# Residual added by TensorE with an identity product and written back by ScalarE, and output products split by tile between gate products

### Which function is being tuned?

```python
# x: (32, 256, 128), DIM_INNER = 192
x1 = layernorm(x)
hg = einsum('bsd,ed->bse', x1, W_hg) + b_hg          # W_hg: (384, 128)
hidden, gate = split(hg, 2, axis=-1)
# in linear form, per channel along the sequence:
#   a = sigmoid(-gate);  v = sigmoid(gate) * g(hidden)
#   h_t = a_t * h_{t-1} + v_t                          # 256 steps, from h0
y = einsum('bse,ed->bsd', h, W_out.T) + b_out         # 192 -> 128
x = x + y                                             # the residual of the change
x = x + attention_and_experts(layernorm(x))
```

### What does the change do?

PE now begins the output bank with the residual: an identity product (`ident` as weights, `X` as the moving fp32 data, 512 columns) for each half of an octet, with the output products added on top. ACT copies the bank to `X` (`residual`) in place of DVE's `add_y`. The output products are issued tile by tile (`y_piece`), each of the four after one half (hidden or gate) of the products of units `3j+4` and `3j+5`. The copy of octet `j` stands on ACT after the sigmoids of unit `3j+6`, and those of the last two octets after all the sigmoids.

```diff
@@ block.scalar
+            def residual(j):
+                act.wait_ge(y_done, j + 1)
+                for h in range(2):
+                    copy(tiles(X, 2 * j + h), bank[6 - 2 * (j % 2) + h][:, :].rearrange("p (n d) -> p n d", d=D))\
+                        .then_inc(x1_ready, 1)
+
             for u in range(NCH * NO):
                 gates(u)
+                if u % NCH == 0 and u > NCH:
+                    residual(u // NCH - 2)
+            residual(NO - 2)
+            residual(NO - 1)
@@ block.vector
-            def add_y(j):
-                dve.wait_ge(y_done, j + 1)
-                for h in range(2):
-                    x = tiles(X, 2 * j + h)
-                    V.tensor_tensor(x, bank[6 - 2 * (j % 2) + h][:, :].rearrange("p (n d) -> p n d", d=D),
-                                    x, ALU.add).then_inc(x1_ready, 1)
-
...
                 scans(u)
-                if u % NCH == 2 and u > NCH:
-                    add_y(u // NCH - 1)
...
             moments3(1)
-            add_y(NO - 1)
@@ block.tensor
-            def hidden_gate(u):
+            def hidden_gate(u, k):
                 s, c, j = u % 2, u % NCH, u // NCH
-                if c == 0:
+                if c == 0 and k == 0:
                     pe.wait_ge(xt_lo, j + 1)
-                if u == 1:
+                if u == 1 and k == 0:
                     pe.wait_ge(b3_ready, 1)
-                if u >= 2:
+                if u >= 2 and k == 0:
                     pe.wait_ge(sig_g, u - 1)
                     pe.wait_ge(g_ready, u - 1)
+                w = slice(DI * k + HK * c, DI * k + HK * c + HK)
+                for n, (wp, xp) in enumerate(((0, 0), (0, 1), (1, 0))):
+                    for h in range(2):
+                        last = mm(bank[2 * s + k][HK * h:HK * h + HK, :], whg[:, wp, w],
+                                  HTS[:, xp, 1024 * j + 512 * h:1024 * j + 512 * h + 512],
+                                  start=n == 0, stop=n == 2)
+                last.then_inc(hg_done, 1)
+
+            def y_piece(j, t):
+                if t == 0:
+                    if j >= 2:
+                        pe.wait_ge(x1_ready, 2 * j - 2)
+                    pe.wait_ge(scan_done, 2 * NCH * (j + 1))
+                    for h in range(2):
+                        mm(bank[6 - 2 * (j % 2) + h][:, :], ident,
+                           tiles(X, 2 * j + h).rearrange("p n d -> p (n d)"), stop=False)
+                d = slice(P * t, P * t + P)
+                for c in range(-1, NCH):
+                    for h in range(2):
+                        r = slice(HK * h, HK * h + HK)
+                        dst = bank[6 - 2 * (j % 2) + h][:, d]
+                        if c < 0:
+                            last = mm(dst, ones16[r, :], bo16[r, 0, :], start=False, stop=False)
+                        else:
+                            last = mm(dst, ot[j % 2][r, c, d], wout[r, c, :], start=False, stop=c == NCH - 1 and t == 3)
+                if t == 3:
+                    last.then_inc(y_done, 1)
+
+            for u in range(NCH * NO):
                 for k in range(2):
...
-            def y_step(j):
-                if j >= 2:
-                    pe.wait_ge(x1_ready, 2 * j - 2)
-                pe.wait_ge(scan_done, 2 * NCH * (j + 1))
-                for t in range(4):
...
-            for u in range(NCH * NO):
-                hidden_gate(u)
-                if u % NCH == 1 and u > NCH:
-                    y_step(u // NCH - 1)
-            y_step(NO - 1)
+                    hidden_gate(u, k)
+                    if u > NCH and u % NCH:
+                        y_piece(u // NCH - 1, 2 * (u % NCH) - 2 + k)
+            for t in range(4):
+                y_piece(NO - 1, t)
```

More of the change, by code:

```diff
@@ L1383, in _ @@
             pe.wait_ge(preset, 4)
-            def hidden_gate(u):
+            def hidden_gate(u, k):
                 s, c, j = u % 2, u % NCH, u // NCH
-                if c == 0:
+                if c == 0 and k == 0:
                     pe.wait_ge(xt_lo, j + 1)
-                if u == 1:
+                if u == 1 and k == 0:
                     pe.wait_ge(b3_ready, 1)
-                if u >= 2:
+                if u >= 2 and k == 0:
                     pe.wait_ge(sig_g, u - 1)
                     pe.wait_ge(g_ready, u - 1)
-                for k in range(2):
[L1395 to L1401, removed]
```

### What did one profiled run look like?

The page is one execution under the profiler, slowest core; times in us unless marked ns, Lnnn a source line. Parts: engine busy times, 40 slices in busy tenths (PEclk is TensorE's granted clock), DMA queues, the critical chain, the costliest instruction groups (busy, mean ns, idle before and its releaser), DMA issues.

```text
span 1008.4 us, 25427 instructions
## 1 busy us (share of the span) xinstructions
PE 773.6 (77%) x8366; PEld 479.7 (48%) x8367; DVE 803.9 (80%) x1600; ACT 582.9 (58%) x1198; POOL 534.3 (53%) x669
## 2 busy tenths in 40 slices
PE   3678676689999898989888888849989999993000
PEld 2445454324444443434344444438878888873000
DVE  7798988788886989898988885168999888888412
ACT  6754478557776777777667778325545555551000
POOL 9600389502253635341133777738887076665775
PEclk9999999969997999999889999559999999997555
DMA  8730025311110111111011120115544345544422
GB/s 196 285 141 1 2 84 173 126 44 54 55 54 28 55 55 55 55 34 34 18 33 55 54 65 26 45 37 118 135 119 130 89 126 131 133 116 110 123 75 73
DMA packets 132073, 84.19 MB, mean 83 GB/s; under 512 B 54520, under 2 KB 117628, under 8 KB 131982
## 3 DMA queue, kind: packets, MB, share of 16 engines
q1 hardware_dynamic: 123790, 66.20, 22.9%
q0 software_dynamic: 8192, 16.79, 6.2%
HBM read 30.25 MB, written 41.94 MB: 72 GB/s over the span
## 4 chain that ended last, share of the span: by engine, by line
PE 57%; DVE 10%; POOL 10%; issue 9%; ACT 8%; DMA 1%; ACTq 0%; POOLq 0%; DVEq 0%; SPq 0%
PE bank L1357 53%; ACT arena L870 5%; POOL Z L771 3%; POOL HT L771 3%; PE bank L1542 2%; DVE arena L1053 2%; PE bank L1361 1%; POOL xh L500 1%; POOL rr L496 1%; ACT arena L779 1%; PE bank L1549 1%; DVE QK L1313 1%; DVE arena L1121 1%; DVE Z L1037 1%; DVE mom L972 1%
## 5 line engine op out<-in xcount | busy, mean ns | idle before, releaser
L1121 DVE TENSOR_REDUCE arena<-bank 128x2 f32<-128x512 f32 x512 | 329.8, 686 | 47.5 <-PE bank L1357 43.5
L870 ACT ACTIVATE arena<-bank 128x512 f32<-128x512 f32 x512 | 288.2, 597 | 116.2 <-PE bank L1357 114.1
L1357 PE MATMUL bank<-w2p,QK 128*128 x1280 | 216.7, 246 | 1.4 <-DVE arena L1320 1.4
L1357 PE MATMUL bank<-QK 32*128 32x256 f16 (+1 forms) x2048 | 179.2, 284 | 46.4 <-ACT arena L870 28.0
L945 ACT ACTIVATE arena<-bank,b1s 128x256 f32<-128x256 f32 x320 | 125.3, 475 | 108.3 <-PE bank L1357 96.9
L1357 PE MATMUL bank<-arena,w1h 128*128 128x256 f16 x640 | 166.5, 277 | 5.5 <-DVE arena L1320 2.3
L698 POOL DMA_INDIRECT expert_in<-HT,idx x128 | 134.0, 1047 | 69.0 <-issue 28.6
L1357 PE MATMUL bank<-arena,VA 128*32 128x256 f32 x2048 | 146.2, 406 | 0.7 <-ACT arena L870 0.7
L1357 PEld LDWEIGHTS bank<-QK 32*128 32x128 f16 (+1 forms) x2048 | 51.2, 93 | 169.8 <-ACT arena L870 133.5
L1357 PEld LDWEIGHTS bank<-w2p,QK 128*128 128x128 f16 x1280 | 124.0, 98 | 10.8 <-issue 1.7
L1315 DVE TENSOR_TENSOR QK<-arena,QK 128x1024 f16<-128x1024 f32 x80 | 98.0, 1225 | 2.7
(11 more groups left out here) (158 smaller groups left out, 1149.2 us busy)
## 6 DMA issues: line engine op xcount, KB each, us to landing
QK<-qk_parts SPq DMA_DIRECT2D x96, 128.0 KB, 2.6
expert_in<-arena SPq DMA_DIRECT2D x40, 256.0 KB, 3.1
expert_out<-arena SPq DMA_DIRECT2D x80, 128.0 KB
qk_parts<-arena SPq DMA_DIRECT2D x16, 512.0 KB, 2.9
X<-x SPq DMA_DIRECT2D x8, 512.0 KB, 5.8
wst<-w SPq DMA_DIRECT2D x16, 256.0 KB, 2.7
out<-arena SPq DMA_DIRECT2D x16, 256.0 KB, 2.7
expert_in<-HT,idx POOLq DMA_INDIRECT x128
```

The source lines that it names most:

```text
L870: nc.scalar.activation(PT[t % 8], bank[3 + t % 2][:, :], ACT.Exp, scale=DH ** -0.5)\
L1121: V.tensor_reduce(nmax[n % 2][:, :, 4 * j + g], bank[u % 3][:, :].rearrange("p (q t) -> p q t", q=2), AX.X, ALU.max, negate=True).then_inc ...
L1357: return nc.tensor.matmul(dst, lhsT, rhs, start=start, stop=stop)
```

### How fast was the old version?

| | |
|---|---|
| median of 3 runs | 1010.08 us (1007.26 to 1010.28) |
| profiled execution | 1010.25 us, span 1008.4 us |
| PE busy | 773.6 us (77%) |
| DVE busy | 803.9 us (80%) |
| ACT busy | 582.9 us (58%) |
| POOL busy | 534.3 us (53%) |
| second stage in the trace | about 47 to 130 us |

### What happened to the run time?

Run time went up by 1.4%.

| | before | after |
|---|---|---|
| median | 1009.01 us (10 runs) | 1022.28 us (10 runs) |
| ratio, 95% interval | | 1.0135 [1.0104, 1.0166] |
| profiled execution, span | 1010.25 us, 1008.4 us | 1022.98 us, 1021.2 us |
| busy PE / DVE / ACT | 773.6 / 803.9 / 582.9 us | 787.3 / 798.4 / 592.8 us |

A forecast was written before the change was run, and what follows sets the result against it. The recurrent stage was taken as bound by a ring through PE, ACT and DVE, not one engine. Ring +6, stage end +3 less the add, clock +1 and DVE -2 us led to 1018 us, range 1009 to 1025; slower 0.78.

The forecast's parts named there:

- The price of an identity product: On PE in the recurrent stage: 0.86 us per fp32 product of 512 columns, 1.7 us an octet.
- The ring's growth: Recurrent stage, one last scan to the next: period from 9.6 to about 10.6 us, +1.0 us an octet.
- The split by tile: Output products split by tile let gate halves (0.72 us each) in earlier on PE, giving back some time, total unstated.
- The number of intervals: Recurrent stage: the +1.0 us an octet was counted over six intervals.
- the ring term: Recurrent stage: +1.0 us in each of six intervals, +6 us in all.
- The DVE term (-2): Where DVE is the limit, it saves 2 us by losing its adds (1.26 us an octet).
- The clock term: PE's granted clock fell to 0.85 in one octet; more PE work makes such falls dearer, +1 us.
- The end of the stage: Identity products (1.7 us) and ACT copies (1.2 us) precede the next stage's first ACT work: +3 us after overlap, less the add.
- The other side: Recurrent stage: interleaved gates feed ACT and DVE, 1.26 us leaves the period in seven octets, about 1002 us; faster 0.12.

### Why was the prediction right, and where its terms were off?

The forecast was 1018 us (1009 to 1025), slower; measured were 1022.3 us against 1009.0. The direction and the cause held, and several terms were off: +8 us were forecast on 1010 us and +13.3 us measured. The stage and its end grew by 14.9 us in the traces; that the total came no higher owes something to the attention products, which with the same code took 4.5 us less in the trace after than in the one before. That part is luck.

**The main cause: two identity products on PE stand in the chain from one octet's last scan to the next.** The kernel before has a ring: last scan, output products, gate products, sigmoid, then on DVE value and scans of one unit and product, value and scans of the next, 9.63 us per octet. The change puts 1.9 us of PE work right behind the wait for the scans, where nothing else can run ahead, and the period becomes 11.59 us. With the identity products taken out and all else of the change kept (so that the residual was missing) the kernel took 1006.55 us and the period was 9.71 us. With the same products moved ahead of the wait on the scans it took 1004.57 us and 9.82 us. The kernel before took 1007.73 us beside these two. So neither the amount of work nor the engine is what cost 13 us, but the place.

**The price of an identity product: held.** The estimate was 0.86 us for one fp32 product of 128x512, 1.7 us for two, from the pitch of 0.11 us of the paired 128-column fp32 records. The trace has 1.88 us from the first to the next kind of product. The Trainium skill (FP8 and Floating Point Precision, TensorE Precision Notes) counts four passes through the array for true fp32; four passes of 512 columns at 2.4 GHz are 0.85 us, an estimate by that page, and the trace agrees: the records of the identity products start 0.43 us apart, two to a product.

**The ring's growth: forecast +1.0 us an octet, measured +1.96 us.** This is the step that missed by most. The path was summed as 10.6 us; the part on PE, from the first identity product to the sigmoid that the next value needs, was put at 7.8 us and measured 8.67 us (79.58 to 88.25). The identity products with the change to the next kind took 1.88 for 1.7. The four pairs of output tile and gate half took 1.65 us each where the sum left about 1.5 (7.8 less 1.7, in four). In the kernel before, output tiles followed each other 0.78 us apart at full clock:

```profile
74.83 0.23 PE L1357 MATMUL bank<-arena,ones 64*128 64x128 f16 x2
...
75.61 0.23 PE L1357 MATMUL bank<-arena,ones 64*128 64x128 f16 x2
```

and gate halves 0.72 us (36 records of products, six halves, in 4.33 us from 77.28). In the changed kernel, by the starts at 84.77, 85.65 and 86.42, a tile ahead of a gate half takes 0.88 us and a gate half ahead of a tile 0.77 us. Each turn between the two forms, fp32 products split by rows and fp16 products split by columns, costs PE 0.05 to 0.10 us. The last 0.1 to 0.2 us of the miss are hand-offs between engines, for which the sum had no term (88.06 to 88.25 from PE to ACT, 91.03 to 91.17 from the scan to PE). The Trainium skill (TensorEngine Tiling (Array Packing), Key Properties) says that changing the tiling mode drains TensorE; these starts agree with a cost at each change, and show it as small.

**The split by tile: forecast to give some back, gave nothing at full clock.** With the split alone and DVE's add the period was 9.70 us against 9.63 us before, and the total the same within some 4 us (ratio 0.9994 [0.9959, 1.0030]). With the identity products in place, issuing the tiles in one go gave 11.51 us at full clock against 11.59 us split.

**The number of intervals: six forecast, seven in the trace.** The stage grew by 11.3 us, where the ring term had +6.

**The DVE term (-2): held in effect.** The octet in which DVE also makes the next stage's moments took 11.57 us before and 11.63 us after, while its neighbours at full clock grew by 2.0 us. That it was DVE and not the granted clock of 0.85 that set it before is shown by the kernel with the split alone: the same octet took 11.51 us at full clock. Without the identity products and at full clock, the missing add showed there as 10.48 against 11.51 us.

**The clock term (+1, "more PE work makes falls dearer"): wrong in its direction within the stage.** Before, the granted clock was 0.85 in two of the five octets from 64.43 to 116.07 us; in the changed kernel it was 1.00 in six of seven octets, with more PE work in each. What the rows show ahead of a fall is idle time, not work. Before, PE stood idle about 2.1 us ahead of most octets' output products, and two of five octets fell; in the changed kernel it was 1.6 to 1.7 us ahead of the octets that did not fall. With the output products in one go and an idle time of 2.07 us per octet, three of four octets ran at 0.87 and the kernel took 1031.6 us; with the identity products early and PE never idle in the octets at mid-stage the clock stayed at 1.00 there. The changed kernel's one fall in the stage is at its first identity products, after an idle time of 2.88 us: they ran at the 1.2 GHz level and took 3.5 us for 1.9. This fall comes with the split, not with the identity products: the kernel with the split alone idled 2.92 us there, and its first octet took 12.18 us at a granted clock of 0.77, against 9.54 us at 1.00 before the change. Within the stage gains and losses by the clock about cancel (about 1.6 us a fall): the changed kernel lost one in its first octet, and of the two falls of the kernel before only the one of 11.26 us cost time, as the other lay where DVE was the limit. That idle time is the cause was not tried by itself.

**The end of the stage: forecast +3 us, measured +3.6 us.** Between the last scan and the next stage's first long product, 2.0 us are the identity products, as for the last octet nothing else is left to run beside them: identity and output products together took 6.8 us there, the output products alone 4.8 us before, either time with a fall of the clock. The other 1.5 us are ACT's copy ahead of its first work there, as two runs without the identity products show: 8.6 us with ACT's copy and 7.1 us with DVE's add.

**The other side** (the ring slackens as DVE loses 1.26 us, 1002 us) did not come about as the change stands. The add was not what set the period: with the identity products left out and the split kept, the period was 9.70 us with DVE's add and 9.71 us without it.

### What carries over to other kernels?

Ask of added work not only which engine has room, but on which side of its wait it stands: a product that needs nothing from the awaited result belongs ahead of the wait, where PE's idle time pays for it (1004.6 us against 1022.3 us here for moving one line). Work taken off a busy engine (DVE, 93% of the octet here) gains nothing where the period is a chain through three engines; it gained 1 us only in the one octet where DVE was the limit. And sum such a chain with what the turns between forms of products cost, not with each form's pitch by itself.

### What did the runs show of the hardware?

- Turning between row-split fp32 output products and column-split fp16 gate products costs PE 0.05 to 0.10 us a turn; output tiles in a row have a pitch of 0.78 us, ahead of a gate half 0.88 us. With the tiles split between the gate halves and nothing else changed, PE was busy 7.98 us an octet instead of 7.49.
- PE at 9.82 us busy in 9.82 us kept its granted clock of 1.00, while an octet with an idle stretch of 2.07 us had falls to 0.87. So a busier PE did not mean a lower level here. In the traces of this study idle times of 1.6 to 1.7 us ahead of an octet had no fall behind them, those of 2.0 to 2.3 us had one or not, one of 2.50 us had none, and 2.79, 2.88, 2.92 and 3.01 us each had one.
- The releaser named beside an idle time is the one whose event came last. Where a copy and a scan end 0.04 us apart, it named the copy, for which PE did not wait.
